# The sums of h for the first down pair move to VectorE, and one layernorm moves behind that pair's corrections

**Profiler page.** One profiled execution on the slowest core, in us unless ns is written; L12 is line 12 of the kernel. 1 busy time (PEld: TensorE's weight loads), 2 busy tenths in 40 slices (PEclk: granted clock), 3 DMA queues, 4 the chain that ended last, 5 costly groups with the idle time before them and its releaser, 6 DMA issues.

```text
span 1094.5 us, 16395 instructions; the slowest of 8 cores (1092.9 to 1094.5 us)
## 1 busy us (share of the span) xinstructions
PE 1064.8 (97%) x4988; PEld 485.2 (44%) x4988; DVE 655.4 (60%) x1396; ACT 316.3 (29%) x565; POOL 280.8 (26%) x246
## 2 busy tenths in 40 slices
PE   5999999999999999999999999999999999799996
PEld 4444444444444444444444444444444444344443
DVE  6377504335555555555555777665666665887776
ACT  4434343222222222222222223333343333022222
POOL 4000000101111111111111204566555656225250
PEclk9999999999999999999999999999999999989999
DMA  9978999524344444444444562363432327534443
GB/s 218 206 190 204 203 163 167 114 39 87 87 87 87 87 87 87 87 87 87 87 87 87 108 114 40 40 97 52 56 48 40 40 40 106 106 105 126 113 120 116
DMA packets 173349, 112.23 MB, mean 103 GB/s; under 512 B 146512, under 2 KB 150608, under 8 KB 173264
## 3 DMA queue, kind: packets, MB, share of 16 engines
q1 hardware_dynamic: 151680, 64.77, 28.7%
q0 software_dynamic: 20288, 41.95, 21.8%
q10 hardware_dynamic: 1296, 4.46, 1.2%
HBM read 83.89 MB, written 16.78 MB: 92 GB/s over the span
## 4 chain that ended last, share of the span: by engine, by line
PE 90%; DVE 4%; issue 2%; DMA 1%; ACT 1%; ACTq 1%; POOL 0%; DVEq 0%; POOLq 0%
PE ps L693 20%; PE ps L799 20%; PE ps L712 19%; PE ps L676 13%; PE ps L874 7%; PE ps L870 5%; PE ps L795 3%; PE ps L663 2%; DMA wdT<-wdT 1%; DVE wdT L1492 1%; ACTq L883 0%; PE ps L614 0%; DVE h_act L1332 0%; DVE u_x L1325 0%; DVE st L1272 0%
## 5 line engine op out<-in xcount | busy, mean ns | idle before, releaser
L693 PE MATMUL ps<-s_FM,eT 128*128 128x512 bf16 x1024 | 223.6, 379 | 0.0
L712 PE MATMUL ps<-s_tok,pT 128*128 128x512 bf16 x1024 | 223.5, 379 | 0.0
L693 PEld LDWEIGHTS ps<-s_FM,eT 128*128 128x128 bf16 x1024 | 100.2, 98 | 120.8
L712 PEld LDWEIGHTS ps<-s_tok,pT 128*128 128x128 bf16 x1024 | 100.1, 98 | 120.9
L957 ACT ACTIVATE S_sb<-S_sb,nmx 128x1024 bf16<-128x1024 f32 x64 | 72.7, 1136 | 213.1 <-DVE nmx L1248 213.1
L1239 DVE TENSOR_SCALAR_CACHE_REDUCE S_sb<-ps 128x1024 f32<-128x1024 f32 x64 | 78.2, 1223 | 55.7 <-PE ps L693 52.0
L676 PE MATMUL ps<-xnT,wspT_sb 128*128 128x512 bf16 x448 | 97.3, 379 | 0.9 <-DVE xnT L1145 0.9
L1440 DVE TENSOR_TENSOR tmp<-tmp,ps 128x512 f32<-128x512 f32 x88 | 56.5, 684 | 57.9 <-POOL tmp L563 46.1
L799 PE MATMUL ps<-u_x,wraw 128*128 128x512 bf16 x352 | 90.0, 379 | 0.0
L799 PE MATMUL ps<-xn2T,wsum 128*128 128x512 bf16 x352 | 79.6, 379 | 0.0
L563 POOL TENSOR_TENSOR tmp<-tmp,tmp 128x512 f32<-128x512 f32 x44 | 62.5, 1450 | 50.7 <-ACT tmp L997 50.7
(11 more groups left out here) (137 smaller groups left out, 1334.7 us busy)
## 6 DMA issues: line engine op xcount, KB each, us to landing
xs<-x SPq DMA_DIRECT2D x24, 512.0 KB, 5.8
xr<-x POOLq DMA_DIRECT2D x16, 512.0 KB, 5.8
x_sc<-xr POOLq DMA_DIRECT2D x16, 512.0 KB, 3.1
x1b<-x_sc SPq DMA_DIRECT2D x16, 512.0 KB, 5.1
out<-ob SPq DMA_DIRECT2D x15, 512.0 KB, 4.9
wraw<-wg POOLq DMA_DIRECT2D x24, 256.0 KB, 6.7
wraw<-wu POOLq DMA_DIRECT2D x24, 256.0 KB, 7.8
wdT<-wdT POOLq DMA_DIRECT2D x12, 512.0 KB, 9.6
```

The source lines that it names most:

```text
L693: mm = pe.matmul(bank(2 * slot + half), e_t[:, j, cols], s_FM[:, j, m0:m0 + 512], start=(j == 0), stop=(j == KC - 1))
L712: mm = pe.matmul(bank(pv_bank(t) + nb), pT[:, m, :], s_tok[:, m, nb * 512:(nb + 1) * 512], start=(m == 0), stop=(m == NT - 1))
```

**Timings so far.**

| what | value |
|---|---|
| time, median of 3 runs | 1096.67 us |
| lowest of the 3 | 1096.53 us |
| the profiled execution's own time | 1096.06 us |
| its span, slowest core | 1094.5 us |
| spans of the 8 cores | 1092.9 to 1094.5 us |
| PE busy | 1064.8 us (97%) |
| DVE busy | 655.4 us (60%) |
| ACT busy | 316.3 us (29%) |
| POOL busy | 280.8 us (26%) |
| granted TensorE clock, mean | 0.995 |
| idle of PE ahead of L870 (first product of a group), until DVE L1492 | 7.0 us |

**Reference program.**

```python
x = x + layernorm(attn(layernorm(x), W_spin, b_spin, W_global, W_J, beta))
x = x + layernorm(ffn(layernorm(x), w_gate, w_up, w_down))

def ffn(x, w_gate, w_up, w_down):       # weights int32, times 1/127
    gate = einsum('bsd,hd->bsh', x, wg)  # 1024 -> 3072
    up   = einsum('bsd,hd->bsh', x, wu)
    h    = silu(gate) * up
    return einsum('bsh,dh->bsd', h, wd)  # 3072 -> 1024
```

**Change tried.** For pair 0 GpSimd no longer makes the sums of h for products 5 and 7. VectorE makes all five, in the order 1, 5, 2, 7, 6, after the rewrites 4. The layernorm of plain tile 1 on VectorE moves from between these sums to behind the two corrections of pair 0. ScalarE makes its three copies of pair 0 first, then the layernorm parts of both plain tiles. A helper gives the semaphore and its value for every sum; from pair 1 on GpSimd makes sums 5 and 7 as before.

```diff
+        def h_sum_done(r, m):
+            if r == 0:
+                return v_as, {1: 1, 5: 2, 2: 3, 7: 4, 6: 5}[m]
+            if m in (5, 7):
+                return l_as, 2 * r - 1 + (m == 7)
+            return v_as, 3 * r + 2 + {1: 1, 2: 2, 6: 3}[m]
...
             def a_sum(r):
                 a, b = NPLAIN + 2 * r, NPLAIN + 2 * r + 1
-                if r == 0:
-                    gp.wait_ge(p_k0, 1)
-                else:
-                    gp.wait_ge(p_d, dproduct_done(r - 1, 5))
+                gp.wait_ge(p_d, dproduct_done(r - 1, 5))
...
-            a_sum(0)
             for r in range(N_DPAIR):
...
             s.wait_ge(a_warm, 2)
-            ln_sqrt(0)
             copy_3(0)
-            ln_out(0)
             copy_4(0)
-            ln_sqrt(1)
             copy_1(0)
-            ln_out(1)
+            for t in range(NPLAIN):
+                ln_sqrt(t)
+                ln_out(t)
...
             def h_sum(r, m):
-                if r == 0 and m == 1:
+                if r == 0 and m in (1, 5):
                     v.wait_ge(p_k0, 1)
                 elif r == 0 and m == 2:
                     v.wait_ge(p_dn, 2)
...
                 in0, in1, alu = {
                     1: (h_half(0, a), h_half(1, b), ALU.add),
                     2: (h_half(0, b), h_half(1, b), ALU.add),
-                    6: (h_half(0, b), h_half(0, a), ALU.subtract)}[m]
+                    5: (h_half(0, a), h_half(1, a), ALU.add),
+                    6: (h_half(0, b), h_half(0, a), ALU.subtract),
+                    7: (h_half(1, a), h_half(1, b), ALU.subtract)}[m]
...
             for i in range(4, HALF // 2):
                 wd_sum(1, i)
                 wd_sum(7, i)
-            h_sum(0, 1)
             for i in range(HALF // 2):
                 wd_sum(4, i)
+            for m in (1, 5, 2, 7, 6):
+                h_sum(0, m)
             ln3_plain(0)
-            h_sum(0, 2)
-            ln3_plain(1)
-            h_sum(0, 6)
             for r in range(N_DPAIR):
...
+                if r == 0:
+                    ln3_plain(1)
                 if r + 1 < N_DPAIR:
                     h_sum(r + 1, 1)
```

More of the change, by code:

```diff
@@ L595, in a_sum @@
                                  ).then_inc(l_as, 1)
-                gp.wait_ge(l_as, 2 * r + 1)
+                gp.wait_ge(*h_sum_done(r, 5))
                 gp.tensor_tensor(out=h_half(1, a), in0=h_half(1, a),
@@ L850, in pe_prog @@
                     elif m == 1:
-                        pe.wait_ge(v_as, 3 * r + 1)
+                        pe.wait_ge(*h_sum_done(r, 1))
                     elif m == 5:
                         pe.wait_ge(a_dc, 3 * r + 1)
-                        pe.wait_ge(l_as, 2 * r + 1)
+                        pe.wait_ge(*h_sum_done(r, 5))
                     elif m == 2:
                         pe.wait_ge(a_dc, 3 * r + 2)
-                        pe.wait_ge(v_as, 3 * r + 2)
+                        pe.wait_ge(*h_sum_done(r, 2))
                     elif m == 7:
                         pe.wait_ge(v_f, 2 * r + 1)
-                        pe.wait_ge(l_as, 2 * r + 2)
+                        pe.wait_ge(*h_sum_done(r, 7))
                     else:
                         pe.wait_ge(v_f, 2 * r + 2)
-                        pe.wait_ge(v_as, 3 * r + 3)
+                        pe.wait_ge(*h_sum_done(r, 6))
                     ho = h_operand(r, m)
@@ L1501, in h_sum @@
                     v.wait_ge(p_dn, 2)
-                elif m != 6:
+                elif m in (1, 2):
                     v.wait_ge(p_d, dproduct_done(r - 1, m))
-                if m == 6:
-                    v.wait_ge(v_as, 3 * r + 2)
+                else:
+                    v.wait_ge(*h_sum_done(r, {6: 2, 7: 5}[m]))
                 in0, in1, alu = {
```

**Estimate beforehand.** TensorE waiting for VectorE's weight rewrites between gate/up and down was taken as the bound: 3.1 + 2.8 + 2.9, about 8.9 us, less 0.8 us in pair 1, net 8.1 us; predicted 1088.8 us, range 1087.2 to 1092.5.

**Effect.** Change in run time: -0.35%.

| what | before | after |
|---|---|---|
| median of 6 runs each | 1096.97 us | 1092.61 us |
| ratio after/before (95% interval) | | 0.9965 (0.9954 to 0.9976) |
| the profiled execution's own time | 1096.06 us | 1093.93 us |
| spans of the 8 cores | 1092.9 to 1094.5 us | 1085.3 to 1092.4 us |

The kernel became 0.35% faster (0.24 to 0.46%), some 3.8 us. 8.1 us net were forecast, and the median lies just outside the range given (1087.2 to 1092.5).

The account below looks back on a forecast made before the run.

Parts of the forecast that it names:

- 8.1 us net: Whole kernel: about 8.9 us gained around pair 0's first products, less 0.8 us charged for one wait in pair 1.
- The main cause: Before product 3 of pair 0: without GpSimd's two sums, six rewrites end near 946 to 947 us; the 3.14 us wait goes.
- The step that failed: Before product 4 of pair 0: four sums and six rewrites end near 952 to 953 us, leaving 0.6 to 1.6 of 3.81.
- 3.1 + 2.8 + 2.9: Pair 0: wait before product 3, wait before product 4, and matmuls back at 2.4 GHz; summed to about 8.9 us.
- The clock: Product 4 of pair 0, product 1 included: without the two waits matmuls run at 2.4 GHz, 2.9 us back.
- The layernorm moved behind the corrections: Plain tile 1's layernorm (3.8 us) runs VectorE about 1.7 us later; one wait of 0.8 us charged in pair 1.
- the feared case: Pairs: VectorE's idle time does not absorb the 1.7 us, all seven wait, 12 us against 8, some 1100.5 us.

**Why the prediction was wrong in size and right in mechanism.**

**The main cause, right.** Pair 0 runs its products in the order 3, 4, 1, 5, 2, 7, 6. The forecast said that VectorE's in-place rewrites of the weights for product 3 took 9.29 us instead of 3.69 because GpSimd formed its two sums of h in the same microseconds, and that TensorE's wait of 3.14 us before product 3 would go with them. That wait is 0 on all eight cores now. Shown, not only argued: with two extra GpSimd sums of the same size that nobody waits for, started at the old place in the otherwise unchanged new kernel, the rewrites took 8.61 us on the slowest core, the wait came back (3.08 us there) and the kernel took 1095.05 us against 1095.83 for before beside it, a ratio of 0.9997 in place of 0.9965. With the real sums back on GpSimd it took 1095.98 us (0.9998). Within the interval of 0.1%, some 1.1 us, the gain of 3.8 us is the removal of that collision. The new order of the other work, which both kernels kept, gained 3.0 and 2.4 us up to product 5 and gave 1.0 back in pair 1; of that 1.0 and 0.65 us are left in the mean span of the cores, and nothing clear in the time of the slowest.

The Trainium skill says the same as a rule ("SBUF — State Buffer", Who interferes with whom): "A DVE instruction with two SBUF inputs contends with a GpSimd instruction that reads SBUF", and the one that comes second is blocked until the first is done. The traces agree: on a core of before where a single VectorE sum fell beside GpSimd's first, it took 3.58 us instead of 0.68, and GpSimd's operation 3.48 us:

```profile
942.24 3.58 DVE L1492 TENSOR_TENSOR wds<-wdT 128x1024 bf16<-128x1024 bf16 x1
941.78 3.48 POOL L593 TENSOR_TENSOR h_act<-h_act 128x1536 bf16<-128x1536 bf16 x1 [12.51 <-PE ps L805]
```

**The step that failed: the last weights were taken to be in time.** The forecast had the six rewrites end near 946 to 947 us, only 0.6 to 1.6 us of the 3.81 us of wait left before product 4 (its own positions, 952 to 953 against 951.6 us, give 0.4 to 1.4), and no fall of the clock; it gave the last weight load no time at all. In the kernel before, the collision hid how late the last weights land (the longest of the nine late loads took 16.5 to 18.3 us from issue to landing). Without it the sixth rewrite waits for that DMA on all eight cores (0.61 to 1.51 us, 0.96 us on the slowest), and four sums of weights and the six rewrites for product 4 follow it without a gap, so that the delay reaches product 4 whole. The wait there came to 1.4 to 2.7 us, 2.2 in the mean. When the first two loads of x1 (1.05 MB) were held back until the last weights had landed, the sixth rewrite waited for no DMA, that wait was 0.74 us on every core and the kernel took 1087.65 us, a ratio of 0.9926; applied to the 1096.60 us of before that is 1088.5, against the 1088.8 forecast. So the sum was right for a kernel whose weights come in time (3.1 + 2.8 + 2.9 is 8.8 and not 8.9, which changes nothing), and the missing 4 us are the late weights and what they draw after them. A wait of VectorE for such a load stood in the trace before, 4.61 us long:

```profile
940.94 0.69 DVE L1492 TENSOR_TENSOR wds<-wdT,wdT 128x1024 bf16<-128x1024 bf16 x1 [4.61 <-DMA wdT<-wdT]
```

It should have been asked what the last load would hold up once the work behind it shrinks.

On that the Trainium skill says ("DMA: Bandwidth & Descriptors", Queues, rings and completion order) that each DMA engine goes round robin between the queues it has work for. The run fits it: the x1 loads are issued through another engine's queue (SyncE's, the weights through GpSimd's), and holding them back brought the longest weight load from 16.7 to 18.8 us down to 13.6 to 15.1. So the two took time from each other; in which turns they were served no run shows.

**The clock, half right.** 2.9 us were counted for matmuls at 1.2 GHz that would run at 2.4 GHz. Before, all eight cores ran matmuls of products 3, 4 or 1 slowly. After, four still do, in product 4, at a cost of 1.5 to 1.7 us each (4.27 to 4.44 us against 2.75). That these slow matmuls hang on the wait was shown by filling it with 24 small matmuls: product 4 took 2.75 us on all eight cores and the kernel 1090.02 us (0.9946).

**The slowest core, not counted at all.** Before, every core lost nearly the same. After, the loss depends on when the weights land and on whether the clock falls, and the cores end further apart: over the timed runs that the ratios use the slowest stood 1.6 us above the mean of its run's cores before (35 runs) and 2.9 us after (6 runs), so 1.3 us of the mean gain do not reach the metric. The profiled execution shows it at its largest. From the first plain matmul to product 5 of pair 0 the cores gained 6.3 us on average (38.4 to 32.1), but the slowest one gained 5.2 us over the slowest of before (38.8 to 33.6) and had come into this part 2.1 us later, which the change does not explain (the mean of the eight cores is 927.5 us in both). 1094.5 + 2.1 - 5.2 + 1.0 for pair 1 is 1092.4, its span. With the x1 loads held back the cores of the profiled execution ended within 0.9 us, so this loss too comes with the late weights.

**The layernorm moved behind the corrections, right.** 0.8 us were charged for one wait in pair 1, with the sums of h 1.0 us in time and ScalarE's copy of product 4 and GpSimd's addition later. Two short waits delay pair 1 by 1.0 us: 0.31 us before product 2, until that copy has ended, and 0.39 us before product 7, until the correction that needs the copy and the addition. The delay does not come again in pairs 2 to 7, so the feared case, a wait in all seven pairs worth 12 us, falls. With that layernorm put back ahead of the corrections the waits in pair 1 went, TensorE waited 3.58 us in pair 0 instead, and the kernel took 1096.48 us, against 1096.26 for before beside it (1.0000): the move is needed for the other part of the change to pay.

**The clear result is smaller than forecast:** 3.8 us against 8.1. Nearly the whole difference is the late weights, with the clock and the spread of the cores behind them: without them the ratio was 0.9926.

**What to carry to other kernels.**

When one engine's operation is stretched, look for an engine that reads the same kind of memory in those microseconds, and move the work if the stretched engine can do it for less than it loses: two sums of 0.9 us on VectorE took the place of two of 3.3 us on GpSimd that held it up for 5.6 to 5.8 of their 6.5 us. Before booking the gain, go through the inputs of the work that is to start earlier, the last DMA above all; here the last weights landed 0.6 to 1.5 us after the engine was ready for them, and that with what followed cost half of the forecast, and one line that held back a load nobody needed yet brought the kernel to 1087.65 us. With a metric of the slowest core, ask of each remaining wait how much it differs between the cores, not only its mean.

**What the runs showed of the hardware that was not expected.**

- The fall of the clock is not decided by the length of one wait. After waits of 2.25, 2.34, 2.67 and 2.67 us product 4 ran at 1.2 GHz in part, after 2.15 and 2.47 us it did not, all in one run. With a wait of 3.58 us before product 7 on every core it fell on six of eight. In the kernel before, two cores both waited 3.26 us between the plain tiles and product 3; it fell on one and not on the other. After waits before product 4 of up to 1.67 us behind matmuls at full clock (17 cases: the new kernel's two shortest, eight with later x1 loads, four with small matmuls, three with the layernorm put back) it never fell.
- A GpSimd operation that starts first costs VectorE nearly the operation's whole time: six rewrites of 0.62 us each took 9.29 to 9.52 us on five cores of before, 5.6 to 5.8 us more than alone, beside two GpSimd operations of 6.4 to 6.5 us together.
- GpSimd's operations hardly suffer where they start first: 3.16 and 3.35 us in that collision on one core, 3.10 and 3.09 us in pair 1 of the kernel after. Where VectorE's sum of 0.95 us started first, by 0.03 us, GpSimd's took 3.87 us in place of 3.09 (989.09 and 989.12 us on the slowest core of the kernel after; 3.87 to 3.89 us at that place on all eight). So which of the two starts first decides who pays.
